# Scattering token rows into per-expert ranges inside the shared expert's loop of a mixture-of-experts kernel

**Profile.** One profiled execution on the slowest core, in us unless ns is written; L12 is line 12 of the kernel. 1 busy time (PEld: TensorE's weight loads), 2 busy tenths in 40 slices (PEclk: granted clock), 3 DMA queues, 4 the chain that ended last, 5 costly groups with the idle time before them and its releaser, 6 DMA issues. The chain is left out here.

```text
span 2157.3 us, 42594 instructions
## 1 busy us (share of the span) xinstructions
PE 1600.3 (74%) x10498; PEld 1252.8 (58%) x10501; DVE 1488.0 (69%) x4250; ACT 813.0 (38%) x1873; POOL 906.6 (42%) x1111
## 2 busy tenths in 40 slices
PE   4978999998779437888888807787536788888810
PEld 3866333336679335788888803457525788788810
DVE  5754666666677899566666659867899566666657
ACT  1134666663124240455554502124240455455500
POOL 0000333333000081677777765300072577777744
PEclk9989999999899758999999958898758999999955
DMA  3047334440001050233333352202040233333355
GB/s 109 1 134 237 84 81 82 81 84 0 1 25 60 20 159 2 91 102 100 102 102 100 97 182 78 78 0 76 28 139 22 76 102 100 102 102 100 102 193 214
DMA packets 99206, 191.28 MB, mean 89 GB/s; under 512 B 20717, under 2 KB 55629, under 8 KB 99149
## 3 DMA queue, kind: packets, MB, share of 16 engines
q1 hardware_dynamic: 66044, 109.84, 17.0%
q0 software_dynamic: 27648, 75.53, 11.0%
q10 hardware_dynamic: 5456, 5.25, 0.7%
HBM read 123.43 MB, written 67.11 MB: 88 GB/s over the span
## 5 line engine op out<-in xcount | busy, mean ns | idle before, releaser
L1050 POOL DMA_INDIRECT moe_routed_rows<-xhat,moe_routed_column x288 | 279.5, 970 | 191.7 <-DVE moe_routed_column L896 104.7
L1057 POOL DMA_INDIRECT y_rows<-moe_y,moe_routed_y_column x288 | 284.6, 988 | 103.9 <-issue 74.8
L1234 POOL TENSOR_TENSOR moe_w_lo<-moe_invert_raw,moe_w_hi 128x352 f32 (+3 forms) x128 | 106.0, 863 | 411.7 <-ACT moe_w_hi L1224 411.7
L599 DVE TENSOR_SCALAR at_w<-at_s 128x1024 f32<-128x1024 f32 (+1 forms) x192 | 182.2, 956 | 94.4 <-PE at_s L618 93.2
L917 DVE TENSOR_TENSOR moe_routed_xT_lo<-moe_routed_ps_x,moe_routed_xT_hi 128x256 fp32r<-128x256 f32 x288 | 122.3, 425 | 155.4 <-ACT moe_routed_xT_hi L866 140.2
L569 ACT ACTIVATE at_w<-at_s,threshold 128x1024 f32<-128x1024 f32 (+1 forms) x192 | 173.3, 903 | 120.2 <-PE at_s L618 119.4
L988 PE MATMUL moe_routed_ps_h<-moe_w_hi,moe_routed_xT_hi 128*128 x576 | 214.3, 372 | 0.7 <-issue 0.4
L1274 PE MATMUL moe_invert_ps_inv<-moe_invert_of,moe_invert_at 128*128 128x144 f32 x512 | 120.5, 374 | 120.5 <-DVE moe_invert_of L1249 116.6
L866 ACT CAST moe_routed_xT_hi<-moe_routed_ps_x 128x256 fp32r<-128x256 f32 x288 | 107.3, 373 | 257.2 <-PE moe_routed_ps_x L978 245.0
L978 PE MATMUL moe_routed_ps_x<-ident,moe_routed_rows 128*128 128x128 f32 x576 | 118.4, 287 | 106.5 <-issue 75.0
L935 DVE TENSOR_TENSOR moe_routed_hid_in<-moe_routed_first,moe_routed_ps_h 128x176 f32<-128x176 f32 x288 | 97.2, 338 | 135.6 <-ACT moe_routed_first L874 135.5
(11 more groups left out here) (252 smaller groups left out, 4135.4 us busy)
## 6 DMA issues: line engine op xcount, KB each, us to landing
parts<-pr_parts SPq DMA_DIRECT2D x16, 1024.0 KB, 6.2
sm_sm_combine_rows<-y_rows SPq DMA_DIRECT2D x32, 512.0 KB, 6.3
combine_rows<-y_rows SPq DMA_DIRECT2D x32, 512.0 KB, 6.3
moe_invert_raw<-in_w SPq DMA_DIRECT2D x64, 176.0 KB, 2.4
xhat<-moe_shared_rows SPq DMA_DIRECT2D x64, 128.0 KB, 1.7
Q<-parts SPq DMA_DIRECT2D x96, 64.0 KB
K<-parts SPq DMA_DIRECT2D x96, 64.0 KB
at_Q<-parts SPq DMA_DIRECT2D x96, 64.0 KB
```

The source lines that it names most:

```text
L599: evacuate(dve, it, k, 1, lambda out, s: nc.vector.tensor_scalar(out, s, -THRESHOLD, 0.0, ALU.add, ALU.max))
L1050: nc.gpsimd.indirect_dma_start(out=rows[p][:, :], out_offset=None, in_=source[:, :], in_offset=bass.IndirectOffsetOnAxis(ap=column[p][:, 0 ...
L1057: nc.gpsimd.indirect_dma_start(out=routed["out"][:, :], out_offset=bass.IndirectOffsetOnAxis(ap=y_column[q][:, 0:1], axis=0), in_=y[q][:, ...
```

**Starting point.**

| what | us |
|---|---|
| median of three runs | 2157.21 |
| profiled execution: own time / span | 2159.09 / 2157.3 |
| busy: TensorE / VectorE / ScalarE / GpSimd | 1600.3 / 1488.0 / 813.0 / 906.6 |
| first tile of moe1's shared loop on VectorE | at 648.34 |
| GpSimd: gathers (L1050) / scatters (L1057), 288 of each in both mixtures | 279.5 / 284.6 busy |

**Task.**

```python
logits = jnp.einsum('ed,btd->bte', gate_w, x)          # x is layer-normed, 16 experts
scores = jax.nn.sigmoid(logits) + gate_b
weights, indices = jax.lax.top_k(scores, 4)
weights = weights / weights.sum(-1, keepdims=True)
shared_out = jax.nn.silu(x @ w1_shared) * (x @ w3_shared) @ w2_shared
one_hot = jax.nn.one_hot(indices, 16, dtype=x.dtype)
router_probs = (weights[..., None] * one_hot).sum(-2)
h1 = jnp.einsum('btd,edc->btec', x, w1_routed)         # hidden width 176
h2 = jnp.einsum('btd,edc->btec', x, w3_routed)
h3 = jax.nn.silu(h1 * h2)
experts_out = jnp.einsum('btec,ecd->bted', h3, w2_routed)
routed_out = jnp.einsum('bted,bte->btd', experts_out, router_probs)
x = x + 0.5 * (shared_out + routed_out)
```

**Change tried.**

`xhat`, `route` and `invert_and_split` go. Each expert gets a fixed range of CAP = 4096 + 128 rows in a DRAM buffer `x_slots`. In the shared expert's loop, for every group of four tiles, VectorE picks the experts (`choose`) and computes each pair's row (`place`, with small matmuls for the ranks), and GpSimd scatters every tile's rows four times into the ranges (`Dispatch.send`). A row carries 16 further numbers, the destination in `y_rows` for each expert. Rows wait in a ring of three groups. The first experts' matrix is split in that loop too, now by ScalarE and VectorE. The second matrix, the fill rows behind each expert's count, and the scatters of the last three groups are a stage of their own. In the routed loop SyncE loads a tile's rows and its destination column by plain transfers, at addresses that it reads into registers. GpSimd issues the scatter of the results alone. The loop's turn has eight tiles where it had four; TensorE's matmuls and their waits stay as they were.

```diff
--- before.py
+++ after.py
-Y_ROWS = PAIRS + SLOT_TILES * P
-PT = TOP_K * TILES
-SCATTER_LAG = 6
+CAP = TOKENS + P
+SPARE_TILES = SLOT_TILES - PAIRS // P
+ROW = DIM + EXPERTS
+SLOT_ROWS = EXPERTS * CAP + SPARE_TILES * P
+Y_ROWS = PAIRS + (EXPERTS + SPARE_TILES) * P
+RING = 3
+LATE_GROUPS = 3
...
+class Dispatch:
...
+    def send(self, pool, groups):
+
+        for g in groups:
+            pool.wait_ge(self.slots_ready, g + 1)
+            for j in range(GT):
+                for k in range(TOP_K):
+                    self.nc.gpsimd.indirect_dma_start(
+                        out=self.x_slots[:, :],
+                        out_offset=bass.IndirectOffsetOnAxis(ap=self.slot_i[:, g % RING, j, k:k + 1], axis=0),
+                        in_=self.rows[:, g % RING, j, :], in_offset=None
+                        ).then_inc(self.scattered[(g % RING) * GT + j], 16)
+
+    def wait_slot_free(self, eng, t):
+
+        uses = t // (RING * GT)
+        if uses:
+            eng.wait_ge(self.scattered[t % (RING * GT)], 16 * TOP_K * uses)
+
...
+def shared_and_dispatch(nc, sem, name, X, norm, ident, inp, ws13, ws2, w13, tables, shares, dispatch, slot_tables):
...
+        with nc.Block() as block:
+            @block.sync
+            def _(sp):
+                for n, (e, k) in enumerate(pieces):
+                    if n >= len(raw):
+                        sp.wait_ge(w13_lo_ready, n - len(raw) + 1)
+                    sp.dma_start(raw[n % len(raw)][:, :],
+                                 inp["w13"][k * P:(k + 1) * P, e * 2 * HID:(e + 1) * 2 * HID]).then_inc(raw_loaded[n % len(raw)], 16)
+
+            @block.gpsimd
+            def _(pool):
+                dispatch.send(pool, range(GROUPS - LATE_GROUPS))
...
+                    if s % GT == 1 and live(s // GT - 1, GROUPS):
+                        g = s // GT - 1
+                        if g >= 2:
+                            act.wait_ge(mask_ready, g - 1)
+                        act.wait_ge(logits_ready, GT * (g + 1))
+                        nc.scalar.activation(scores[:, g % 2], logits[:, g % 2], ACT.Sigmoid).then_inc(scores_ready, 1)
+                    if live(s, len(pieces)):
+                        e, k = pieces[s]
+                        act.wait_ge(raw_loaded[s % len(raw)], 16 * (s // len(raw) + 1))
+                        nc.scalar.copy(w13[0][:, k, e, :], raw[s % len(raw)][:, :]).then_inc(w13_hi_ready, 1)
...
+                def choose(g):
+
+                    q = g % 2
+                    dve.wait_ge(scores_ready, g + 1)
+                    chain.link(vec.tensor_tensor(scores[:, q], scores[:, q],
+                                                 gate_b.unsqueeze(1).to_broadcast([P, GT, EXPERTS]), ALU.add))
+                    for j in range(GT):
+                        last = vec.max(top[:, j, :], scores[:, q, j, :])
+                    chain.link(last)
+                    for j in range(GT):
+                        last = vec.max_index(idx[:, j, :], top[:, j, :], scores[:, q, j, :])
+                    chain.link(last)
...
+                    chain.link(vec.tensor_tensor(onehot[:, :, :, :], iota16,
+                                                 idxf[:, :, :].unsqueeze(3).to_broadcast([P, TOP_K, GT, EXPERTS]), ALU.is_equal))
...
+                    chain.link(vec.tensor_tensor(half_mask[:, :], onehot[:, 0:2], onehot[:, 2:4], ALU.add))
+                    vec.tensor_tensor(mask16[:, q], half_mask[:, 0], half_mask[:, 1], ALU.add).then_inc(mask_ready, 1)
...
+                    vec.tensor_tensor(dispatch.rows[:, g % RING, :, DIM:].bitcast(I32), dest[:, :, :],
+                                      pair4[:, GT * g:GT * (g + 1)].unsqueeze(2).to_broadcast([P, GT, EXPERTS]), ALU.add)
+
+                def place(g):
+
+                    dve.wait_ge(ranked, g + 1)
+                    if GT * (g + 1) < TILES:
+                        dve.wait_ge(y_made, GT * (g + 1) + 1)
+                    chain.link(vec.tensor_tensor(slot[:, :, :], rank_cols(0, GT * EXPERTS).rearrange("p (t e) -> p t e", t=GT),
+                                                 base[:, :].unsqueeze(1).to_broadcast([P, GT, EXPERTS]), ALU.add))
+                    vec.tensor_tensor(base[:, :], base[:, :], rank_cols(GT * EXPERTS, (GT + 1) * EXPERTS), ALU.add)
+                    chain.link(vec.tensor_tensor(hot_slot[:, :, :, :], onehot[:, :, :, :],
+                                                 slot[:, :, :].unsqueeze(1).to_broadcast([P, TOP_K, GT, EXPERTS]), ALU.mult))
+                    chain.link(vec.tensor_reduce(slotf[:, :, :], hot_slot[:, :, :, :], AX.X, ALU.add))
+                    vec.tensor_copy(dispatch.slot_i[:, g % RING].rearrange("p t k -> p k t"), slotf[:, :, :]
+                                    ).then_inc(dispatch.slots_ready, 1)
...
+                for s in range(TILES + 5):
+                    if live(s, TILES):
+                        if s >= RING * GT:
+                            dve.wait_ge(x_turned, s - RING * GT + 1)
+                        dispatch.wait_slot_free(dve, s)
+                        norm.apply_tile(X, dispatch.rows[:, (s // GT) % RING, s % GT, 0:DIM], s).then_inc(rows_ready, 1)
+                    if live(s - 1, TILES):
+                        n = s - 1
+                        dve.wait_ge(xT_hi_ready, n + 1)
+                        vec.tensor_tensor(xT_lo[n % 2][:, :, :], pairs_of_rows(ps_x[n % 2][:, 0:DIM]),
+                                          xT_hi[n % 2][:, :, :].bitcast(F32), ALU.subtract).then_inc(xT_lo_ready, 1)
...
+                    if live(s, len(pieces)):
+                        e, k = pieces[s]
+                        dve.wait_ge(w13_hi_ready, s + 1)
+                        vec.tensor_tensor(w13[1][:, k, e, :], raw[s % len(raw)][:, :], w13[0][:, k, e, :].bitcast(F32),
+                                          ALU.subtract).then_inc(w13_lo_ready, 1)
+                    if s % GT == 2 and live(s // GT - 1, GROUPS):
+                        choose(s // GT - 1)
+
+                end = Chain(dve, sem(name + "_end_links"), 64)
+                end.item(0)
+                end.link(vec.tensor_tensor(n_tiles[:, :], base[:, :], expert_base, ALU.subtract))
...
+                end.link(vec.tensor_tensor(reached[:, :, :], iota_slot.unsqueeze(2).to_broadcast([P, SLOT_TILES, EXPERTS]),
+                                           ends[:, :].unsqueeze(1).to_broadcast([P, SLOT_TILES, EXPERTS]), ALU.is_ge))
+                end.link(vec.tensor_reduce(found[:, 0], reached[:, :, 0:EXPERTS - 1], AX.X, ALU.add))
+                end.link(vec.tensor_tensor(reached[:, :, :], reached[:, :, :],
+                                           delta[:, :].unsqueeze(1).to_broadcast([P, SLOT_TILES, EXPERTS]), ALU.mult))
+                vec.tensor_copy(tile_expert, found[:, 0])
+                end.link(vec.tensor_reduce(found[:, 1], reached[:, :, :], AX.X, ALU.add))
+                vec.scalar_tensor_tensor(out=tile_row, in0=iota_slot, scalar=float(P), in1=found[:, 1],
+                                         op0=ALU.mult, op1=ALU.add)
+
+            @block.tensor
+            def _(pe):
+                def rank(g):
+
+                    pe.wait_ge(mask_ready, g + 1)
+                    m = mask16[:, g % 2]
+                    flat = m.rearrange("p t e -> p (t e)")
+                    nc.tensor.matmul(rank_cols(0, GT * EXPERTS), later16[:, :], flat, start=True, stop=False, skip_group_check=True)
+                    for back_by_ in range(1, GT):
...
+                    if live(s - 3, TILES + 1):
+                        n = s - 3
+                        if n >= 2:
+                            pe.wait_ge(y_ready, n - 1)
+                        if n % GT == 0 and n:
...
+def split_second_and_pad(nc, sem, name, inp, w2, dispatch, pad_start):
...
+            @block.sync
+            def _(sp):
+                def load(e):
+                    sp.dma_start(raw[e % len(raw)][:, :, :], inp["w2"][:, e * DIM:(e + 1) * DIM].rearrange(
+                        "(k p) n -> p k n", k=2)).then_inc(raw_loaded[e % len(raw)], 16)
+
+                for e in range(len(raw)):
+                    load(e)
+                sp.dma_start(dispatch.x_slots[EXPERTS * CAP:, :], inp["spare_rows"]).then_inc(padded, 16)
+                for h in range(2):
+                    first = h * EXPERTS // 2
+                    _, starts = nc.values_load_multi_w_load_instructions(
+                        pad_start[0:1, first:first + EXPERTS // 2], engines=[mybir.EngineType.SP], min_val=0,
+                        max_val=EXPERTS * CAP - P,
+                        skip_runtime_bounds_check_because="a count of at most TOKENS beyond the start of an expert's CAP rows")
+                    for n, start in enumerate(starts):
+                        sp.dma_start(dispatch.x_slots[bass.ds(start, P), :],
+                                     inp["pad_rows"][(first + n) * P:(first + n + 1) * P, :]).then_inc(padded, 16)
```

(191 more changed lines are left out.)

448 lines of the change are left out of this document (163 added, 285 removed).

**Effect.** The kernel now needs 2.5% more time.

The changed kernel takes 2213.72 us (median of four runs, 2206.34 to 2215.14), beside 2158.18 us for the kernel before in the same comparison: a ratio of 1.025, 95% interval 1.0225 to 1.0275. It is slower by 2.5%. The profiled execution took 2213.07 us, its span is 2211.3 us.

A forecast was written before the change was run, and what follows sets the result against it. GpSimd's scatters were to pace the shared loop and TensorE to bound the routed loop at 2.42 us per tile. Savings of 2 x (24 + 8) = 64 us gave 2093 us, range 2045 to 2140.

The forecast's parts named there:

- first scatter: Shared loop of moe1: the first group's slots are known after eight steps, near 680 us.
- 80 scatters done: Shared loop of moe1: 80 scatters on GpSimd bring the loop to about 772 us.
- 48 late scatters done: Before moe1's routed loop: 48 scatters take until about 856 us, against about 864, saving 8 us per mixture.
- The routed loop: Routed loop: without gathers on GpSimd, TensorE bounds it at 2.42 us per tile instead of 2.59, saving 24 us per mixture.
- The step that failed: Shared loop: GpSimd's scatters set the pace, since VectorE needs less than the 4.5 us of four scatters.
- GpSimd's idle time before the last scatters: After the 80 scatters: GpSimd idles some 24 us while VectorE places the last groups and builds the slot tables.
- The scatter's price: Dispatch on GpSimd: one scatter costs 1.1 to 1.15 us in straight-line code with fewer waits.
- From the last scatter to the routed loop: End of moe1's dispatch: scatters ending about 856 us were set against GpSimd's start about 864, with nothing added between.
- The strongest way to the other side: Scatters take 1.5 us, dispatches end some 30 us later, SyncE holds routed tiles at 2.6 us: about 2215 us; slower: 0.13.

**Why the prediction was wrong.**

The measured time is 2213.72 us, 2.5% slower, where 2093 us (2045 to 2140) was forecast. The main cause is a lockstep in the shared expert's loop. The change put the split of the experts' first weight matrix into that loop, with ScalarE's high part and VectorE's low part of one piece in the same step. ScalarE makes the high part behind its waits on TensorE, and VectorE ends its step with the low part. So each step lasted a round trip VectorE, TensorE, ScalarE, VectorE, 5.9 us on the mean, where the loop before had 2.1 us. With VectorE's low part moved one step later and nothing else changed, the kernel took 2127.3 us, inside the forecast range: the lockstep cost 86 us, more than the whole loss of 55 us. Of its 43 us per mixture, 17 lay before the first scatter, 8 in the first 80 scatters and 18 in GpSimd's idle time after them.

Term by term, in moe1:

| term | forecast | measured |
|---|---|---|
| one scatter on GpSimd, issue included | 1.1 to 1.15 us | 1.27 us |
| first scatter | near 680 us | 690.7 us |
| 80 scatters done | about 772 us | 805.3 us |
| GpSimd idle until the late scatters | 24 us | 47.0 us |
| 48 late scatters done | about 856 us | 914.3 us |
| last scatter to first routed tile | nothing | 9.5 us |
| saved in the routed loop | 24 us | 26.4 us |

- **The routed loop** was right in mechanism and size. GpSimd had been full with a gather and a scatter per tile; without the gathers a tile takes 2.33 us instead of 2.59, with TensorE busy 92% and GpSimd waiting 62 of 100 us.
- **The step that failed** is that the scatters pace the shared loop, since VectorE, 81% busy before the extra work, needs less than the 4.5 us of four scatters. VectorE's work did fit: it was busy 11 to 12 of 20 us, and with its low part a step later it made a tile in 4.0 us before the scatters held it. But between 690 and 850 us it stood waiting for ScalarE's weight copy for 58 us. Busy time was summed where the order of waits across the engines had to be followed. The loop, not GpSimd, set the pace, so the first scatter came 11 us late and GpSimd waited 3 us before each later group.
- **GpSimd's idle time before the last scatters**, 24 us in the forecast, was taken for the placing of the last groups and the slot tables alone. As the loop itself was behind, eight steps were still to come when GpSimd had done its 80, and the three late groups could not start before the barrier. With two of these groups moved ahead of the barrier, and the lockstep kept, the kernel took 2180.0 us, 34 us less. With the low part a step later and one group moved, it took 2083.8 us, 3.5% faster than the kernel before; that it lies 9 us from the forecast is part luck, as the forecast had no group moved.
- **The scatter's price** was too low by some 0.15 us: 7 us on the 48 late scatters of a mixture, and 19 us on all 128 where nothing else holds GpSimd. By the forecast's own price the late ones would have ended near 851 us, not 856. The 0.3 us of issue ahead of each indirect transfer was expected to shrink in straight-line code; it is 0.30 us there too.
- **From the last scatter to the routed loop** the forecast put nothing: it set the end of the scatters against GpSimd's first gather in the kernel before, which came 3.0 us ahead of the first routed tile (863.2 to 866.2). Here 9.5 us passed, 6.5 us more per mixture.
- **The strongest way to the other side**, scatters of 1.5 us beside a full VectorE and a routed loop held at 2.6 us per tile by SyncE's transfers, was put at about 2215 us. The time came out there by luck, through another mechanism: a scatter took 1.27 us with its issue, VectorE was not full (11 to 12 of 20 us), so that condition was not met, and the routed loop ran at 2.33 us.

TensorE's clock is not the main cause. Its granted mean from 720 to 780 us was 0.57 to 0.67 of 2.4 GHz in the slow loop and 0.67 to 0.76 in the one with the low part a step later, which was 86 us faster with GpSimd pacing it, not TensorE. It is a part of the round trip, though: ScalarE waited 1.48 us for TensorE's product before 738.12 us, with matmuls of 0.51 us, and 0.80 us before 742.11 us, with matmuls of 0.33 us. By these two waits it adds up to some 0.7 us to a step, an estimate; it was not tested apart.

**What to carry to other kernels.**

When side work that passes from one engine to another is put into a software-pipelined loop, let the second engine take it a step later than the first makes it; in the same step, at the end of both engines' lists, it turned this loop into one round trip per step, with VectorE busy 11 to 12 of 20 us and ScalarE 6 to 7. Before busy times are added up for such a loop, write down for each engine what the last wait of a step needs from the others in the same step. Work on a serial queue that is kept back behind a barrier can move ahead of it if the queue is idle there and its inputs are ready: look for the gap first.

**What the runs showed of the hardware.**

An indirect transfer of 128 rows of 1,088 bytes costs GpSimd 0.97 us and 0.30 us of issue ahead of it in straight-line code; with rows of 1,024 bytes, in the loop of the kernel before, it was 0.97 to 0.99 and 0.31 to 0.33 us.

ScalarE switches between two function tables for each group of four tiles in the shared loop. Its timeline in the kernel after:

```profile
742.32 0.37 ACT L931 CAST moe_shared_hT_hi<-moe_shared_ps_t 88x256 fp32r<-88x256 f32 x1
742.71 1.28 ACT L938 ACT_TABLE_LOAD   x1
744.00 0.26 ACT L938 ACTIVATE moe_shared_scores<-moe_shared_logits 128x64 f32<-128x64 f32 x1
```

From the end of one operation to the start of the next it cost 744.00 - 742.69 = 1.31 us, and the weight copy of that step stands behind it. The Trainium skill, "ScalarE: Activation LUTs", section "What ACT_TABLE_LOAD costs", gives 1283 ns for the load, which agrees, and 1380 ns of drain with it, which this stretch does not show.

A scatter that starts inside a long operation of VectorE with two SBUF operands is held. With two of the three late groups moved ahead of the barrier (timeline; VectorE's operations and the scatters):

```profile
836.45 2.56 DVE L1049 TENSOR_TENSOR moe_shared_reached<-moe_iota_slot,moe_shared_ends 128x2304 f32<-128x2304 f32 x1
837.18 2.67 POOL L839 DMA_INDIRECT x_slots<-moe_rows,moe_slot_i  x1 [0.30 <-issue]
839.05 2.40 DVE L1051 TENSOR_REDUCE moe_shared_found<-moe_shared_reached 128x144 f32<-128x2160 f32 x1
840.16 0.96 POOL L839 DMA_INDIRECT x_slots<-moe_rows,moe_slot_i  x1 [0.30 <-issue]
```

The first scatter took 2.67 us and ended 0.84 us after the operation of 836.45 us, while the next, beside a reduction of one operand, took 0.96 us. The next operation of the first kind (841.48 us, 2.56 us long) held a scatter in the same way, to 0.85 us after its end. The Trainium skill, "SBUF — State Buffer", section "SBUF: two separate sides", says that a VectorE operation with two SBUF inputs and a GpSimd operation that reads SBUF lock each other out of a shared port pair; this agrees. The short operations of the shared loop cost the scatters little: the mean of the 256 in the kernel after is 0.985 us.

A stage that ended with GpSimd's scatters was followed by a pause: 10.13 us of GpSimd's idle time with the two groups moved, against 0.9 us in the kernel after, where VectorE's table ended the stage at 851.35 us and GpSimd went on at 852.28. What that pause is made of was not tested.
